# First attention's prepare stage split between the combine stage before it and the head of attention

## What was changed

For the first attention (`alibi`) there is no prepare stage. The combine stage before it becomes `combine_and_prepare`: it loads the weights, GpSimd scales q's weights and makes all the weights' lower halves, and the first four sequences are normalized, turned and split while the last ones are combined. Attend does the same for the other four sequences: norm and normalizing at VectorE's head, turning and splitting at the end of its first slot. The tiles of `rel` and `wo` are loaded in attend, behind the first tokens, in both attentions. The second attention keeps its prepare. Some buffers share memory: slots and turned tokens (`pair_hi`, `pair_lo`), and two buffers of the mixture with the room of the weights' halves. `norm_chain` is the former chain of the norm, over a slice of the tiles.

```diff
 def attention(core, att):
+    xt_hi, xt_lo = core.pair_hi, core.pair_lo
+    if not att.alibi:
+        prepare(core, att.pre, att.w, xt_hi, xt_lo, att.w_split)
         core.end_phase()
+    attend(core, att, xt_hi, xt_lo, rest=range(HALF, B) if att.alibi else ())
+    core.end_phase()
...
 def prepare(core, pre, w, xt_hi, xt_lo, w_split):
-                sp.dma_start(wo[:], w["out"].rearrange("(n p) c -> p n c", p=P)).then_inc(s_w, 16)
-                sp.dma_start(rel[:], w["rel"]).then_inc(s_w, 16)
-                sp.wait_ge(s_w, 32)
...
 def attend(core, att, xt_hi, xt_lo, rest=()):
                 for j in range(TT):
                     tokens(0, j)
+                sp.dma_start(rel[:], att.w["rel"]).then_inc(s_rel, 16)
+                if rest:
+                    sp.dma_start(bout[:], att.w["b_out"].rearrange("(o d) -> o d", o=1)
+                                 .broadcast_to([P, D])).then_inc(s_bout, 16)
+                sp.dma_start(wo[:], att.w["out"].rearrange("(n p) c -> p n c", p=P)).then_inc(s_wo, 16)
...
+            @block.gpsimd
+            def _(pool):
+                if rest:
+                    pool.wait_ge(s_bout, 16)
+                for j, b in enumerate(rest):
+                    pool.wait_ge(s_xn, j + 1)
+                    tiles = x[:, TT * b:TT * (b + 1)]
+                    nc.gpsimd.tensor_tensor(tiles, tiles, bout[:, None, :].broadcast_to([P, TT, D]),
+                                            ALU.add).then_inc(s_bias, 1)
...
+                def turn_rest(j):                                  # TensorE
+                    pe.wait_ge(s_xn, j + 1)
+                    if j >= 2:
+                        pe.wait_ge(s_xl, j - 1)
+                    for t in range(TT):
+                        ins = pe.transpose((turn0, turn1)[j % 2][:, P * t:P * t + P], xn[:, j, t], ident[:])
+                    ins.then_inc(s_turned, 1)
...
+                    if isinstance(b, int) and b == 0 and k == 2:   # end of slot(b, k)
+                        pe.wait_ge(s_wo, 16)
+                    if rest and isinstance(b, int) and b == 0 and k == 0:
+                        for j in range(HALF):
+                            turn_rest(j)
...
+                if rest:                                           # ScalarE, before its slots
+                    norm_root(core, act, st, rest_tiles, s_var, s_root, 1)
...
+                    if rest and isinstance(b, int) and b == 0 and k == 0:
+                        for j in range(HALF):
+                            rest_high(j)
...
+                if rest:                                           # VectorE, before its slots
+                    norm_chain(core, dve, Links(dve, s_chain), st, rest_tiles, s_var, s_root, 1)
+                    for j in range(HALF):
+                        normed(j)
+                dve.wait_ge(s_rel, 16)
...
+                    if rest and isinstance(b, int) and b == 0 and k == 0:
+                        for j in range(HALF):
+                            rest_low(j)
+                        dve.wait_ge(s_bias, HALF)
...
+def combine_and_prepare(core, pre, combine_t, expert_out, half_inv, att):
...
+            @block.gpsimd
+            def _(pool):
+                pool.wait_ge(s_q_in, 32)
+                by_head = wq.rearrange("p (h d) -> p h d", h=H)
+                nc.gpsimd.tensor_tensor(by_head, by_head, q_scale[:, :, None].broadcast_to([P, H, DH]),
+                                        ALU.mult).then_inc(s_qs, 1)
+                pool.wait_ge(s_qs, 1)
+                for i, (at, part) in enumerate(((1, wk), (2, wv[:]), (0, wq))):
+                    pool.wait_ge(s_wh, i + 1)
+                    nc.gpsimd.tensor_tensor(w_split[:, at, 1], part, w_split[:, at, 0].bitcast(F32),
+                                            ALU.subtract).then_inc(s_wl, 1)
+                pool.wait_ge(s_bout_in, 16)
+                for b in range(HALF):
+                    pool.wait_ge(s_xn, b + 1)
+                    tiles = x[:, TT * b:TT * (b + 1)]
+                    nc.gpsimd.tensor_tensor(tiles, tiles, bout[:, None, :].broadcast_to([P, TT, D]),
+                                            ALU.add).then_inc(s_bias, 1)
...
+                    ins.then_inc(s_mix, 1)                         # TensorE, end of sequence b
+                    if b == B - 2:
+                        turn_tokens(0)
+                        turn_tokens(1)
+                for b in range(2, HALF):
+                    turn_tokens(b)
...
+                for b in range(4):                                 # ScalarE
+                    rows_copy(b)
+                weights_high(1, wk, s_k_in, 16)
+                rows_copy(4)
+                weights_high(2, wv[:], s_v_in, 16)
+                rows_copy(5)
+                weights_high(0, wq, s_qs, 1)
+                norm_root(core, act, st, first_tiles, s_var, s_root, 1)
+                rows_copy(6)
+                rows_copy(7)
+                for b in range(HALF):
+                    xt_high(b)
...
+                for b in range(HALF + 1):                          # VectorE
+                    add(b)
+                    if b > 0:
+                        stats(b - 1)
+                dve.wait_ge(s_stat, TT * HALF)
+                norm_chain(core, dve, Links(dve, s_chain), st, first_tiles, s_var, s_root, 1)
+                normed(0)
+                normed(1)
+                add(HALF + 1)
+                stats(HALF)
+                normed(2)
+                add(HALF + 2)
+                stats(HALF + 1)
+                normed(3)
+                xt_low(0)
+                xt_low(1)
+                add(HALF + 3)
+                stats(HALF + 2)
+                stats(HALF + 3)
+                xt_low(2)
+                xt_low(3)
```

More of the change, by code:

```diff
@@ L33 @@
 N_PAIRS = B * PAIRS
+HALF = B // 2
 CAUSAL = TT * (TT + 1) // 2 * P
@@ L87, in start_at_one, with __init__, __call__ @@
         engine.sem_inc(s, 1)
[L90 to L104, removed]
-    even, odd = bn[:, :, 1], bn[:, :, 4]
[L107 to L115, removed]
+class Links:
+    def __init__(self, engine, semaphore):
+        self.engine, self.semaphore, self.count = engine, semaphore, 0
+    def __call__(self, ins):
+        self.count += 1
+        ins.then_inc(self.semaphore, 1)
+        self.engine.wait_ge(self.semaphore, self.count)
@@ new lines, in norm_chain @@
+def norm_chain(core, dve, link, st, tiles, s_var, s_root, turn, rms=False):
+    nc, bn = core.nc, core.tile_stats[:, tiles]
+    mean, var, ve, a, rstd, root = (st[k][:, tiles] for k in ("mean", "var", "ve", "a", "rstd", "root"))
+    even, odd = bn[:, :, 1], bn[:, :, 4]
+    link(nc.vector.tensor_tensor(mean, even, odd, ALU.add))
+    link(nc.vector.tensor_scalar(mean, mean, 0.5, None, ALU.mult))
+    link(nc.vector.tensor_tensor(a, even, odd, ALU.subtract))
+    link(nc.vector.tensor_tensor(a, a, a, ALU.mult))
+    link(nc.vector.tensor_tensor(var, bn[:, :, 2], bn[:, :, 5], ALU.add))
+    link(nc.vector.tensor_scalar(var, var, 1.0 / D, None, ALU.mult))
+    link(nc.vector.scalar_tensor_tensor(out=var, in0=a, scalar=0.25, in1=var, op0=ALU.mult, op1=ALU.add))
@@ L125, in layer_norm_stats_on_vector, with norm_root @@
[L125 to L128, removed]
+        nc.vector.tensor_scalar(ve, var, EPS, None, ALU.add).then_inc(s_var, 1)
+    dve.wait_ge(s_root, turn)
+    link(nc.vector.reciprocal(rstd, root))
+    refine_root(nc, link, rstd, ve, a)
+def norm_root(core, act, st, tiles, s_var, s_root, turn):
+    act.wait_ge(s_var, turn)
+    core.nc.scalar.activation(st["root"][:, tiles], st["ve"][:, tiles], ACT.Sqrt).then_inc(s_root, 1)
@@ L131, in stats_buffers @@
+ALL = slice(0, NT)
 def stats_buffers(core, ctx, pre):
@@ L133, in stats_buffers, with __init__, attention, prepare @@
     return st
-def attention(core, pre, w, alibi):
-    with ExitStack() as ctx:
+class Attention:
+    def __init__(self, core, ctx, pre, w, alibi, qk):
         def sb(name, shape, dt=F32):
             return core.sb(f"{pre}_{name}", shape, dt, ctx)
[L143 to L149, removed]
+        self.pre, self.w, self.alibi, self.qk = pre, w, alibi, qk
+        self.w_split = sb("w_split", [P, 3, 2, H * DH], F32R)
+def attention(core, att):
+    xt_hi, xt_lo = core.pair_hi, core.pair_lo
+    if not att.alibi:
+        prepare(core, att.pre, att.w, xt_hi, xt_lo, att.w_split)
         core.end_phase()
-        attend(core, pre, alibi, xt_hi, xt_lo, w_split, wo, rel)
-        core.end_phase()
-def prepare(core, pre, w, alibi, xt_hi, xt_lo, w_split, wo, rel):
+    attend(core, att, xt_hi, xt_lo, rest=range(HALF, B) if att.alibi else ())
+    core.end_phase()
+def prepare(core, pre, w, xt_hi, xt_lo, w_split):
     nc, x, ident, bank = core.nc, core.x, core.ident, core.bank
@@ L193, in _ @@
             def _(sp):
[L194 to L200, removed]
-                sp.dma_start(wo[:], w["out"].rearrange("(n p) c -> p n c", p=P)).then_inc(s_w, 16)
```

(148 more changed lines are left out.)

109 lines of the change are left out of this document (57 added, 52 removed).

## What the kernel has to compute

```python
x = x + 0.5 * soft_moe(layernorm(x))       # 8 experts x 64 slots
x = x + attention_alibi(layernorm(x))      # 16 heads of 64; causal, ALiBi slopes; + b_out
x = x + 0.5 * soft_moe(layernorm(x))
x = x + 0.5 * top_moe(layernorm(x))        # 2 of 8 experts for each sequence
x = x + attention_causal(layernorm(x))     # q direct; k and v through a low rank
x = x + 0.5 * top_moe(layernorm(x))
```

```python
qkv = x @ w_qkv; q = q * 64 ** -0.5
sim = q @ k.T + rel * slopes               # rel = -|i - j|, causal mask
out = softmax(sim) @ v
return out @ w_out + b_out
```

## Where the time went without the edit

| | |
|---|---|
| time, median | 2108.09 us |
| profiled execution: time, span | 2109.13 us, 2107.3 us |
| TensorE busy | 1899.8 us, 90% |
| VectorE busy | 1747.1 us, 83% |
| ScalarE busy | 1444.5 us, 69% |
| GpSimd busy | 131.7 us, 6% |
| mean granted TensorE clock | 0.958 of full speed |

### One profiled run, no edit

One profiled execution on the slowest core, in us unless ns is written; L12 is line 12 of the kernel. 1 busy time (PEld: TensorE's weight loads), 2 busy tenths in 40 slices (PEclk: granted clock), 3 DMA queues, 4 the chain that ended last, 5 costly groups with the idle time before them and its releaser, 6 DMA issues. The chain is left out here.

```text
span 2107.3 us, 44892 instructions
## 1 busy us (share of the span) xinstructions
PE 1899.8 (90%) x13339; PEld 1485.0 (70%) x13339; DVE 1747.1 (83%) x5149; ACT 1444.5 (69%) x3798; POOL 131.7 (6%) x124
## 2 busy tenths in 40 slices
PE   5989579999999999979988696899999999999589
PEld 3878557777777777757877584677777777777377
DVE  6867679999999899968775696898999999999687
ACT  3546158778778787856562683787777787788477
POOL 0012100000000000000030230000000000000042
PEclk9999779999999999999999797999999999999799
DMA  2002100000000000000020321000000000000042
GB/s 67 1 11 70 27 14 9 11 3 8 11 3 8 9 5 8 1 21 1 1 60 1 101 80 36 10 4 11 8 3 11 6 5 11 6 5 1 5 115 82
DMA packets 68964, 44.65 MB, mean 21 GB/s; under 512 B 9432, under 2 KB 61648, under 8 KB 68816
## 3 DMA queue, kind: packets, MB, share of 16 engines
q1 hardware_dynamic: 68816, 43.11, 7.2%
HBM read 32.52 MB, written 2.10 MB: 16 GB/s over the span
## 5 line engine op out<-in xcount | busy, mean ns | idle before, releaser
L522 ACT ACTIVATE a_prob<-a_prob,a_neg_max 128x512 f32<-128x512 f32 (+3 forms) x1024 | 571.4, 562 | 247.6 <-DVE a_neg_max L585 247.6
L585 DVE CUSTOM_DVE_ANT_0 a_prob<-bank,a_rel 128x512 f32<-128x512 f32 (+3 forms) x1024 | 430.7, 486 | 14.9 <-issue 11.7
L456 PE MATMUL bank<-ident,a_prob 128*128 128x128 f32 x2560 | 376.1, 278 | 14.7 <-DVE a_prob L614 7.2
L456 PEld LDWEIGHTS bank<-ident,a_prob 128*128 128x128 f32 x2560 | 292.2, 141 | 103.1 <-ACT a_pt L527 43.2
L614 DVE TENSOR_SCALAR a_prob<-a_prob,a_inv 128x512 f32<-128x512 f32 (+3 forms) x1024 | 314.8, 382 | 4.5
L473 PE MATMUL bank<-a_pt,a_v 128*64 128x512 f32 (+3 forms) x2048 | 304.0, 439 | 0.0
L473 PEld LDWEIGHTS bank<-a_pt,a_v 128*64 128x64 f32 x2048 | 136.0, 136 | 152.6 <-issue 119.0
L527 ACT COPY a_pt<-bank 128x512 f32<-128x512 f32 x384 | 218.2, 569 | 5.2 <-PE bank L456 5.2
L522 ACT ACTIVATION_READ_ACCUMULATOR a_prob<-a_prob,a_neg_max 128x1 f32 x1024 | 198.1, 193 | 0.0
L421 PE MATMUL bank<-a_k_pair,a_q_pair 64*128 64x128 f32 (+3 forms) x1024 | 180.5, 347 | 14.5 <-DVE a_k_pair L601 9.4
L592 DVE COPY a_pt<-bank 128x512 f32<-128x512 f32 x256 | 175.2, 684 | 8.0 <-PE bank L456 7.8
(11 more groups left out here) (237 smaller groups left out, 3699.6 us busy)
## 6 DMA issues: line engine op xcount, KB each, us to landing
t_w<-in_L_ffn_w SPq DMA_DIRECT2D x64, 256.0 KB, 3.9
early<-in_L_ffn_w SPq DMA_DIRECT2D x32, 256.0 KB, 2.9
a_xt_seq<-a_xt_hi SPq DMA_DIRECT2D x64, 64.0 KB, 1.8
a_xt_seq<-a_xt_lo SPq DMA_DIRECT2D x64, 64.0 KB, 1.9
x_tokens<-in_L_attn_x SPq DMA_DIRECT2D x4, 512.0 KB, 7.8
out<-x_tokens SPq DMA_DIRECT2D x8, 256.0 KB, 2.4
early<-in_L_attn_w_qkv SPq DMA_DIRECT2D x2, 512.0 KB, 4.8
a_wo<-in_L_attn_w_out SPq DMA_DIRECT2D x2, 512.0 KB, 5.7
```

Of the source, the lines that this page charges most:

```text
L456: ins = pe.transpose(turn_to[c][:, col:col + P], prob[:, ring, u, src:src + P], ident[:])
L522: nc.scalar.activation(tile, tile, ACT.Exp, bias=neg_max[:, ring, o:o + 1], scale=-1.0, accum_out=total[:, ring, o:o + 1]).then_inc(s_e, 1)
L585: nc.vector.tensor_tensor_reduce(out=prob[:, ring, u, at:at + size], in0=score_at(u, i), in1=rel[:, T - size:T], scale=-slope, scalar=-MAS ...
```

## On the chip

Change in run time: -0.93%.

The changed kernel takes 2088.25 us against 2108.65 us before, 20.4 us less: ratio 0.9907, 95% interval 0.9894 to 0.9920. Of the four launches of the kernel before, one took 6006.84 us; the others took 2107.71 to 2109.21 us, and the ratio is taken from them alone. The profiled execution took 2088.88 us with a span of 2087.1 us.

What follows compares the result with a forecast made beforehand. TensorE was taken to bound combine, and VectorE, alone and in order, prepare behind it. Scores 24 us earlier, less 4.5 for the first slot and 1 for rel, gave about 19 us saved: 2089 us, between 2082 and 2097.

Steps and rivals of the forecast that it cites:

- VectorE's work inside combine: Combine's tail, after the norm's chain: four normalizations of 1.77 us, three additions, four statistics, four remainders; 16.7 us, until 244.9.
- The head of attention: First attention, start to first scores: chain 3.4 us, four normalizations 4.5 to 7.1, two remainders 1.4, rel wait; about 10.5.
- 24 us earlier scores: First attention: first scores at 256 us instead of 280.34, some 24 us earlier.
- The detour of the first slot: End of first slot: other four sequences pass between TensorE, ScalarE and VectorE over two banks; 4 to 5 us given back.
- VectorE's wait for rel in the second attention: Second attention, before VectorE's first remainder: it now waits for rel, costing about 1 us.
- GpSimd's subtractions as the danger: Lower halves in combine: subtractions many times longer than additions hold VectorE's operands, some 10 us more each; about 2118 us.

## Review

### Why the prediction was right, and which of its terms were off

The forecast was 2089 us, between 2082 and 2097; 2088.25 us was measured. The main cause is the one it named: VectorE gets from combine to the first attention's slots in 57.9 us instead of 86.4, 28.5 us less, of which the first slot gives 4.5 us back. The 57.9 and 86.4 us run from TensorE's first transposition in combine to VectorE's first reciprocal of softmax sums in the attention.

- **What the 28.5 us consist of.** Three parts, each measured. With only the loads moved into combine the old kernel took 2101.65 us, and the stretch was 6.1 us shorter: VectorE no longer stood for the loads at prepare's start. With the weights' work moved there too, on GpSimd, and rel and wo loaded in attend, the kernel took 2100.64 us and the stretch was 3.7 us shorter still. The split of the sequences, half under TensorE's combine and half at the head of attention, made the last 18.6 us, or 13.4 us after what the first slot gives back against that kernel.
- **VectorE's work inside combine, four normalizations, three additions, four statistics and four remainders: mis-sized, 16.7 us predicted (its terms add up to 16.6), 13.8 us measured** (228.58 to 242.34). The prediction priced all four normalizations at the 1.77 us that the first ones took in prepare with GpSimd beside them; they took 3.12 us for two and 1.09 us each for the others, 1.8 us less, because GpSimd's additions fell mostly on other operations. The other 1.1 us is that each operation starts somewhat before the one ahead of it has ended (by 0.08 us at most of these places), so that durations taken one by one add up to too much. The Trainium skill, "SBUF — State Buffer", section "SBUF: two separate sides", says that VectorE and GpSimd share a pair of ports as an exclusive lock; the traces agree, 1.79 us beside GpSimd and 1.09 us without.
- **The head of attention: 10.5 us predicted from its start to the first scores, 9.4 us measured.** There too the normalizations ran clear of GpSimd (4.19 us for four), which was still without b_out. So 24 us earlier scores were forecast and 28 came.
- **The detour of the first slot, in which the other four sequences are turned and split: 4 to 5 us predicted, 4.5 us measured** (from 10.54 to 15.04 us between the first two reciprocals).
- **VectorE's wait for rel in the second attention: 1 us predicted, 1.75 us measured** at its first remainder (7.86 us after the stage's first transfer instead of 6.11). From that attention's norm to its first reciprocal 1.1 us of it were left; but with only the loads moved, and rel loaded as before, that stretch was 0.8 us longer too, so that this small term is not well resolved. The same wait at the first attention's head, 0.67 us, had no number of its own in the forecast.
- **What the sum left out: 2.8 us in stretches whose operations the forecast left alone,** +0.7 us before combine, +1.6 us between the attentions, +0.5 us in the second attention's loop. They offset much of the 4.5 us by which the gain of 28.5 us had been underrated, so the total is closer than its terms. The 0.7 us is within the spread of the eight kernels measured, whose operations there are the same: 200.6 to 202.3 us, with the changed kernel at the upper end. The 1.6 us goes with the kernels that treat the second half at the head of attention: 367.1 to 367.8 us in four of these, 365.6 to 366.2 us in the four others. Its cause was not isolated.
- **GpSimd's subtractions as the danger: did not happen.** They took 2.4 us each, 2.6 had been estimated, and the last ended over 5 us before VectorE's next long string. With the weights' work put back on VectorE, in combine's gaps, attention started as early (40.83 us after combine's first transposition, against 40.82). Up to there it is worth nothing that GpSimd does it; that it left the path is. In the first slots this kernel, and another with 24 one-column operations added ahead of that work, then lost about 2 us (third reciprocal 84.9 and 84.8 us after combine's first transposition, against 82.7 in the changed kernel), at a granted TensorE clock of 0.77 and 0.78 of full speed against 0.87 between 250 and 280 us. Why the clock was lower there is not shown.
- **The kernel with the weights put back on VectorE took 2097.16 us all the same, 9 us more.** Most of the loss stands in the second attention's loop, whose operations are the same: 639.9 us instead of 631.3. With the weights on GpSimd and four one-column operations on VectorE in their place, the kernel took 2094.24 us; with the weights on VectorE and 24 one-column operations ahead of them, 2085.20 us. So the loop's time depends on what stands ahead of it in VectorE's program; that the waits are for instructions is argued from the traces, not isolated. The forecast had no such term, and it held partly by luck: from the kernel before to the changed one a turn of that loop (one sequence) went only from 80.6 to 80.8 us, while these edits moved it between 80.3 and 81.9, and with the slowest of them the time was just past the range's upper end (2097.16 us against 2097).

### What to carry to other kernels

Where one engine works through a stage alone, in order, price its string of operations term by term, and look for the idle time of that engine in the stage before: what is moved there is won once, and the waits it also had (here the loads) are won with it. The durations to take are those under the neighbours the operation will have, not those it had. When an edit changes the time by some tenths of a per cent, compare the traces stretch by stretch before believing a cause: a stretch that nobody touched can carry the whole difference.

### What the runs showed of the hardware

- **A loop's time depends on the program ahead of it.** VectorE's waits at the head of one turn of the second attention's loop, with no releaser that the profile shows, were one of 1.09 us before the change, 0.82 and 0.35 us after it, 0.97 and 1.12 us with four operations more ahead, 0.76 and 1.28 us with four others, and one of 0.75 us with another 24. The whole loop moved by 11 us (628.5 to 639.9 us) while its operations stayed the same. The Trainium skill, "Runtime: NRT & Kernel Launch", section "Instruction fetch mechanics", says that a taken branch to a block of instructions that is no longer held makes the engine wait for a fetch. The traces agree in that instructions are loaded anew in every turn, 5 packets in the fastest kernel and 6 in the changed one; but the kernel before, with a single wait, loads 6 too, and the size of such a block no run here shows.
- **GpSimd beside VectorE.** A lower half of 128x1024 elements took VectorE 1.23 us with GpSimd idle and 2.02 us in prepare, with GpSimd adding b_out; a normalization of four tiles 1.09 and 1.79 us. Of the four tiles at 264.62 below the first alone pays: it takes 1.03 us instead of 0.33 and ends 0.08 us after GpSimd's addition. A remainder, which reads one operand from PSUM, takes 0.68 us beside GpSimd (at 253.31) and 0.69 us without (at 270.56). In the kernel before:

```profile
253.58 1.26 POOL L213 TENSOR_TENSOR x_tokens<-x_tokens,a_bout 128x512 f32 x1 [0.79 <-DVE a_xn L230]
253.91 2.02 DVE L251 TENSOR_TENSOR a_w_split<-early,a_w_split 128x1024 fp32r<-128x1024 f32 x1
...
264.29 1.27 POOL L213 TENSOR_TENSOR x_tokens<-x_tokens,a_bout 128x512 f32 x1 [2.30 <-DVE a_xn L230]
264.62 1.80 DVE L230 TENSOR_SCALAR a_xn<-x_tokens,a_st_mean,a_st_rstd 128x128 f32<-128x128 f32 x4
```

- **TensorE's clock in the gap.** In the kernel before, the granted clock was 0.50 of full speed, the lower of its two levels (1.2 GHz), from 246 to 272 us, when TensorE was busy for 8.9 of 26 us; in the changed kernel it was 0.77 over the same stretch of the trace, with 19.3 us busy. The first scores of the first attention ran at a granted clock of 1.00 in the changed kernel (252.5 to 254.7 us; TensorE stood 1.3 us before them) and of 0.57 with the weights on VectorE (251.4 to 254.8 us; 2.2 us before them): two matmuls of 64x512 took 0.42 and 0.69 us. VectorE's first operation on the scores came 10.9 and 11.7 us after the attention's start.
